# Layer norm of a quantised MLP: normalise three tiles behind instead of five, with rings of two buffers instead of six

## The diff under test

`BACK`, the number of tiles by which ScalarE's `normalise` follows `lower`, goes from 5 to 3, and the buffers of mean and variance, of `rstd` and of `shift` go from rings of six to rings of two. The waits that guard the buffers follow: `root(t)` now waits for `normalise(t - 2)` instead of `normalise(t - 6)`, and `statistics(t)` for the shift of t - 2 instead of t - 6.

```diff
-        BACK = 5
-        RING = BACK + 1
-        mv = [sb(f"mlp_mv{u}", [P, 2]) for u in range(RING)]
-        rstd = [sb(f"mlp_rstd{u}", [P, 1]) for u in range(RING)]
-        shift = [sb(f"mlp_shift{u}", [P, 1]) for u in range(RING)]
+        mv = [sb(f"mlp_mv{u}", [P, 2]) for u in range(2)]
+        rstd = [sb(f"mlp_rstd{u}", [P, 1]) for u in range(2)]
+        shift = [sb(f"mlp_shift{u}", [P, 1]) for u in range(2)]
...
-                    u = t % RING
-                    wait(pool, s["mlp_norm"], t - RING + 1)
+                    u = t % 2
+                    wait(pool, s["mlp_norm"], t - 1)
...
-                    wait(dve, s["mlp_shift"], t - RING + 1)
-                    nc.vector.bn_aggr(mv[t % RING][:, :], stats[t % 2][:, :]).then_inc(s["mlp_var"], 1)
+                    wait(dve, s["mlp_shift"], t - 1)
+                    nc.vector.bn_aggr(mv[t % 2][:, :], stats[t % 2][:, :]).then_inc(s["mlp_var"], 1)
...
-                    u = t % RING
+                    u = t % 2
...
-                for t in range(N + BACK):
+                for t in range(N + 3):
                     if t < N:
                         lower(t)
-                    if t >= BACK:
-                        normalise(t - BACK)
+                    if t >= 3:
+                        normalise(t - 3)
                     if 4 <= t + 2 < N and t >= 2:
                         seed(t + 2)
```

## The computation

```python
def _layernorm(x, axis=-1, eps=1e-05):
    m = jnp.mean(x, axis=axis, keepdims=True)
    v = jnp.var(x, axis=axis, keepdims=True)
    return (x - m) / jnp.sqrt(v + eps)

def _quant_per_tensor(x):
    scale = jnp.maximum(jnp.max(jnp.abs(x)), MIN_RANGE) / QP
    return (_ste_round(x / scale), scale)

def _qlinear(x2d, w, b):
    xq, sx = _quant_per_tensor(x2d)
    wq, sw = _quant_per_tensor(w)
    out = jnp.matmul(xq, wq.T) + b[None, :]
    return out * (sw * sx)

h = _qlinear(x.reshape(-1, D), w1, b1)
h = jax.nn.gelu(h, approximate=False)
o = _qlinear(h, w2, b2)

h = _layernorm(h + _L0_attn_ref(...), axis=-1)
h = _layernorm(h + _L0_ffn_ref(...), axis=-1)      # the layer norm of the change
h = _layernorm(h + _L1_attn_ref(...), axis=-1)
h = _layernorm(h + _L1_ffn_ref(...), axis=-1)
```

## Baseline

| | |
|---|---|
| median of three executions | 1469.38 us (1468.88 to 1470.38) |
| the profiled execution | 1468.88 us, its span 1467.1 us |
| PE busy | 1252.7 us, 85% |
| VectorE (DVE) busy | 1010.5 us, 69% |
| ScalarE (ACT) busy | 789.6 us, 54% |
| GpSimd (POOL) busy | 489.9 us, 33% |
| from 428 to 486 us: ACT, DVE, POOL, PE busy | 53.1, 46.7, 42.4, 32.8 us of 58 |

### One profiled run, no edit

The page is one execution under the profiler, slowest core; times in us unless marked ns, Lnnn a source line. Parts: engine busy times, 40 slices in busy tenths (PEclk is TensorE's granted clock), DMA queues, the critical chain, the costliest instruction groups (busy, mean ns, idle before and its releaser), DMA issues. The chain is left out here.

```text
span 1467.1 us, 38067 instructions
## 1 busy us (share of the span) xinstructions
PE 1252.7 (85%) x13888; PEld 914.5 (62%) x13889; DVE 1010.5 (69%) x2057; ACT 789.6 (54%) x1518; POOL 489.9 (33%) x642
## 2 busy tenths in 40 slices
PE   5799999997775559999999999999841899999698
PEld 3577777775234348788778888888631444444476
DVE  4888888886798437777777777777658344444476
ACT  3355555554789435555555555555411466656365
POOL 2223333331637202221221211221104466666233
PEclk9899999998899779999999999999965899999899
DMA  7020200000000663334444344333336233334585
GB/s 310 2 88 2 88 2 2 2 2 2 0 1 1 181 141 95 99 95 109 105 109 109 101 114 106 95 95 96 98 140 258 80 136 132 129 128 137 183 249 175
DMA packets 176279, 146.55 MB, mean 100 GB/s; under 512 B 139904, under 2 KB 149248, under 8 KB 174976
## 3 DMA queue, kind: packets, MB, share of 16 engines
q1 hardware_dynamic: 165904, 115.15, 27.0%
q0 software_dynamic: 9216, 28.32, 5.6%
q10 hardware_dynamic: 1008, 0.98, 0.2%
HBM read 91.47 MB, written 52.95 MB: 98 GB/s over the span
## 5 line engine op out<-in xcount | busy, mean ns | idle before, releaser
L1226 POOL TENSOR_TENSOR normed<-probs,inv 128x512 f32<-128x512 f32 x64 | 66.8, 1044 | 429.0 <-DVE inv L1310 429.0
L1325 DVE TENSOR_TENSOR oT_lo<-ps_o,oT_hi 64x256 bf16<-64x256 f32 x256 | 108.0, 422 | 99.4 <-ACT oT_hi L1191 96.8
L85 PE MATMUL ps_p<-h1T_hi,wqkv_hi 128*128 128x256 bf16 x512 | 142.2, 278 | 7.7 <-DVE h1T_lo L1255 6.3
L86 PE MATMUL ps_p<-h1T_lo,wqkv_hi 128*128 128x256 bf16 x512 | 141.5, 276 | 0.0
L87 PE MATMUL ps_p<-h1T_hi,wqkv_lo 128*128 128x256 bf16 x512 | 141.3, 276 | 0.0
L1785 ACT COPY ps_eu<-bias_e 128x1024 f32 x72 | 73.1, 1017 | 89.9 <-DVE g L1822 80.7
L1146 ACT COPY qkv<-ps_p 64x512 f32<-64x512 f32 x128 | 73.6, 575 | 89.1 <-PE ps_p L87 88.4
L1861 PE MATMUL ps_eu<-we_hi,xT_hi 128*128 x288 | 110.2, 383 | 7.0 <-issue 2.9
L1191 ACT CAST oT_hi<-ps_o 64x256 bf16<-64x256 f32 x256 | 93.9, 367 | 40.5 <-PE ps_o L1449 38.3
L1861 PE MATMUL ps_eu<-we_lo,xT_hi 128*128 x288 | 109.7, 381 | 0.0
L1861 PE MATMUL ps_eu<-we_hi,xT_lo 128*128 x288 | 109.7, 381 | 0.0
(11 more groups left out here) (287 smaller groups left out, 3709.6 us busy)
## 6 DMA issues: line engine op xcount, KB each, us to landing
value_rows<-v_tok SPq DMA_DIRECT2D x128, 128.0 KB, 2.5
v_in<-value_rows SPq DMA_DIRECT2D x32, 512.0 KB, 4.1
pair_g<-gated_rows SPq DMA_DIRECT2D x32, 512.0 KB, 4.6
patches<-patches_in SPq DMA_DIRECT2D x3, 3072.0 KB, 10.3
ew_f<-we_in SPq DMA_DIRECT2D x16, 512.0 KB, 4.4
expert_weights<-ew_hi SPq DMA_DIRECT2D x17, 256.0 KB, 2.0
expert_weights<-ew_lo SPq DMA_DIRECT2D x17, 256.0 KB, 2.4
qkv<-fold_in SPq DMA_DIRECT2D x2, 2048.0 KB, 17.5
```

Of the source, the lines that this page charges most:

```text
L85: nc.tensor.matmul(out, sh, mh, start=first and k == 0, stop=False)
L86: nc.tensor.matmul(out, sh, ml, start=False, stop=False)
L1325: ins = nc.vector.tensor_tensor(lo[q, pp], src[64 * pp:64 * pp + 64, ip], hi[q, pp], ALU.subtract)
```

## On the chip

The edit cost 0.92% of the run time.

| | before | after |
|---|---|---|
| median | 1469.13 us (6 runs, 1467.57 to 1470.38) | 1481.99 us (6 runs, 1481.09 to 1485.69) |
| span of the profiled execution | 1467.1 us | 1482.2 us |
| first lower to last normalise of the stage | 424.47 to 485.31: 60.8 us | 424.81 to 499.59: 74.8 us |

The change makes the kernel slower by 12.9 us, ratio 1.0092 with a 95% interval of 1.0079 to 1.0104. In the profiled executions, whose spans are 15.1 us apart, the stage itself is 13.9 us longer.

The account below looks back on a forecast made before the run. With three tiles of lead, a 5.45 us loop through ScalarE, VectorE and GpSimd was to set 1.82 us a tile instead of ScalarE's 1.75. 1469.4 + 2.5 + 0.5 gave about 1472.4 us, range 1470.2 to 1475.5.

Parts of the forecast that it names:

- the head: Start of the MLP's last part: first normalise waits for the first shift's end at 432.0, fifth lower starts near 432.8.
- where the change acts: Last part of the quantised MLP, about 425 to 486 us, where ScalarE is full at 1.75 us a tile.
- the three-tile loop: Lower t+1 to lower t+4 through residual, shift and normalise: 5.45 us, 1.82 us a tile instead of 1.75; 2.5 us lost.
- the rings do not bind: Buffers in rings of two: normalise t-2 has ended before root t wants its buffer.
- the way from residual to shift: VectorE residual to GpSimd shift start, without backlog: 2.19 us, with the epsilon step stretched to 0.57 us, then the power.
- lower to residual: Loop's first term, from a lower on ScalarE to its residual on VectorE: 2.19 us.
- the stretched shifts: Some GpSimd shifts start just behind a VectorE quantise and stretch from 0.27 to 0.60 us; 0.5 us added in all.
- how the two add: Loop and head loss of 2.5 us plus 0.5 us for stretched shifts, added to 1469.4 us.
- The range to 1475.5 us: Far side of the forecast: shifts stretched at every tile, 1.93 us a tile, about 1475.5 us.
- strongest other way: Epsilon step not stretched: loop 5.1 us, 1.70 us a tile, ScalarE full, 1469.8 us; chance of same 0.47.

## Afterwards

### Why the prediction was wrong

**Main cause.** The shorter lag of normalise costs 12.9 us: with it alone, and rings of six, the kernel took 1483.15 us, while with the rings of two alone it took 1467.85 us, both against 1468.77 us before. It costs that because a lead of three tiles no longer covers the chain lower, down product, residual, aggregation, GpSimd's three steps, normalise when GpSimd's small instructions are stretched by VectorE's `quantise_hidden`. With an instruction in its place that reads PSUM and stretches none of them, the same lag took 1468.73 us, ratio 0.999 to before. The pauses that follow from the stretching then bring TensorE's clock down to 0.5 of its rate, and this makes the larger part: with matmuls added at every tile that held the clock at 1.0, the full change took 1473.68 us, so some 8 us of the 12.9 go with the clock and 4.9 us with the pauses themselves. Most of the 8 us goes with the steady pulse of three tiles and not with every fall of the clock: with 40 matmuls added once, at the head of the stage, the clock still fell about every ten us (0.85 on average) and the kernel took 1475.39 us.

**Right: where the change acts, and the way.** The prediction said that ScalarE was full at 1.75 us a tile, that the longer lag hid the chain, and that the three-tile loop would now set the pace and make the kernel slower. In steady stretches ScalarE was busy in 43.0 of 43 us before and 40.0 of 50 us after, and it waits 17.1 us for shifts in the stage where it waited 4.3 us.

**Right: the rings do not bind.** It said that normalise t-2 has ended before root t wants its buffer. The rings alone changed nothing (ratio 0.9993), though VectorE then waits 8.5 us in all for buffers.

**Right: the head, and the way from residual to shift.** It had the first normalise start at the end of the first shift, 432.0; it started at 432.40, in a run whose stage began 0.34 us later. From the residual on VectorE to the shift, GpSimd's third instruction, it forecast 2.19 us, with GpSimd's first instruction, the epsilon step, stretched to 0.57 us; measured were 2.18 us.

**Wrong: lower to residual, taken at 2.19 us.** The prediction's loop of three tiles was 5.45 us: 2.19 from lower to residual, 2.19 from residual to shift, 0.27 for the shift, 0.80 from normalise to the next lower. The first term was read from the steady state of before, where the down product of 8 matmuls took 1.05 us at the full clock, and was kept for a loop with pauses. But it depends on the clock: after 2.2 us of idle time the granted clock is 0.5, that is 1.2 GHz, the product takes 1.89 us, and the distance becomes 3.03 us in every turn of three tiles. This is 0.84 us of the 1.38 us by which the loop of 6.83 us exceeds the forecast 5.45. The rows for it were in the trace of before, in the head of the stage:

```profile
425.58 5.92 PE L910 MATMUL ps_f<-w2q,hq 128*128 128x256 bf16 x32 [2.71 <-ACT hq L859]
```

```profile
424.00:428.00 4.00, 2.42 (x12) 1.74 (x13) 2.25 (x5) 2.43 (x3) 0.00 (x0) 0.50 0.01 2
428.00:430.00 2.00, 2.00 (x11) 1.42 (x10) 1.77 (x5) 1.62 (x3) 0.05 (x1) 0.50 0.03 8
```

There TensorE was idle for 3.54 us, worked for 0.49 us, was idle for 2.71 us, and its first products ran at 0.50. The idle time was in the prediction's own figures too: it moved the fifth lower from 430.73 to 432.8 us, which leaves TensorE idle from 431.50 us to about 433.9 us (an estimate with the 1.11 us from a lower to its product), and it gave this no cost. Measured were 2.45 us, and the next product ran at 0.50. The page "TensorE: Matmul & The Clock Gate" of the Trainium skill, section "HAM oscillation — how this bites in real kernels", describes a loop in which the wait after each batch of matmuls lets the clock fall, so that every next batch starts slow. The trace agrees with the pattern: 0.50 in 440.9 to 444.2 us, 0.99 in the stretch before it, which ends in idle time. In the page's loop the work is shorter than the wait for DMA behind it; here each turn has 4.59 us of matmuls and a wait of 2.2 us, and the clock falls all the same.

**Wrong: the stretched shifts, sized at 0.5 us in all.** The prediction named the mechanism and took it for an exception. In the pulse it is the rule: the shift that ends the chain starts 0.08 us after `quantise_hidden` and takes 0.77 us instead of 0.27, and the normalise starts 0.81 us after the shift and not 0.27, which is the other 0.54 us of the loop. With the clock held full, half of the shifts are still stretched, and the stage goes at 1.96 us a tile, not 1.82. Over the 27 tiles behind the head that is 3.8 us where the prediction added 0.5 us; the stage of that run is 67.1 us long instead of 60.8, and the kernel 4.9 us slower, where the prediction had 3.0. The page "SBUF — State Buffer" of the Trainium skill, section "Who interferes with whom", says that VectorE and GpSimd share a port pair, that `tensor_scalar` in a two-port mode holds it for its whole length, and that a VectorE instruction with at most one SBUF input outside those modes does not contend. The runs agree in both directions: 0.54 to 0.83 us for the epsilon steps and shifts that ran into the SBUF form, each of them ending 0.04 to 0.14 us after it, and at most 229 and 268 ns for all 64 of them with the form that reads PSUM. No run shows the ports themselves.

**Wrong: how the two add.** Both costs were treated as terms of a sum over tiles. They feed one another: a stretched shift makes ScalarE pause, ScalarE's pause makes TensorE pause, the clock falls, the residual comes late, the tiles bunch in threes, and within the bunch VectorE's `quantise_hidden` come 1.61 us apart: the first stretches the epsilon step, and the shift starts just behind the second. The range to 1475.5 us allowed for stretching at every tile and had no room for the clock. The prediction's strongest other way, an epsilon step that is not stretched, a loop of 5.1 us and a full ScalarE, is what the run with the PSUM form shows. In this kernel it was not to be had: in the steady state of before the epsilon step takes 0.22 us, but then GpSimd's second instruction, the power, is stretched from 0.57 to 0.86 us, and from the epsilon step to the shift are 1.41 us (457.30 to 458.71), against 1.46 us with the epsilon step stretched.

**Left open.** The split between clock and stretching is that of one order of removal. Taking the stretching away first removes everything, the fall of the clock behind the head with it; holding the clock first leaves 4.9 us. Whether the low clock, once there in a stall, would keep itself up with unstretched steps was not tried: without the stretching the idle time at the head was 1.71 us instead of 2.45 us, and the clock did not fall. Which property of VectorE's instruction stretches GpSimd's, its source, type or width, was not taken apart either.

### What to carry to other kernels

Here the lag between producer and consumer had to cover the chain at its worst durations, not at those of the undisturbed steady state: with five tiles of lead the stretched GpSimd steps (0.85 us and more for the power, up to 0.61 us for a shift) were in the trace and cost nothing. Before shortening a lag, add up the loop with each step as it runs after a pause: matmuls at the lower clock, and small GpSimd instructions at the length that they have behind a VectorE instruction like this one, which reads and writes SBUF. If the loop then exceeds the lag times the pace of the engine that sets it, look for a pulse: here it made the loss 12.9 us, where the same lag with the clock held full cost 4.9 us. The number of buffers in a ring is a separate question: here two were enough.

### What the hardware showed that was not expected

- The clock fell without a long idle stretch. In the run with matmuls added at the head alone it dropped near 441.9 us although the three idle times before it were 0.89, 1.30 and 0.97 us, each between products of 1.05 us. Before the change, with 0.70 us between the same products, it never fell in the steady part. In the run with `quantise_hidden` reading PSUM one idle time of 1.71 us did not bring it down.
- The low clock lasts for one part of a pulse only: the first product and most of the second run at 0.5, the third at 1.0, and the idle time of 2.2 us that follows brings it down again, in nine pulses about 6.8 us apart.
- A VectorE instruction of 0.72 us lengthens a GpSimd instruction of 128x1 from 0.22 to 0.57 us or from 0.27 to as much as 0.83 us, and the profile shows that as busy time of GpSimd, not as a wait.
